# A hybrid transformer block on one core: batch 1's tokens are normalized and turned during batch 0's output product, and tokens and output weights lie elsewhere

## The edit

`Wo` for batch 0 goes into `WoT_A`, a tensor of 32 KB per partition at the address where `QS` lies; for batch 1 it stays over `a_XT`. `a_XL` moves from `a_S` to `a_D`. For batch 0, SyncE fetches `Wo` after the last step's `pv_full`, and four token tiles of batch 1 after the last step's `u_ready`; the other four tiles and the weights are issued among the fetches of `a_EX`. DVE normalizes four tiles around the last two calls of `finalize`, and the other four each behind the two additions of an output tile. PE turns four tiles before the output product, and one ahead of each of the output tiles 1 to 4. The writes to `QS` and `KS` for batch 1's first group wait for `o_full`. Two constants pass through `a_S` instead of `a_D`.

```diff
@@ -139,6 +139,8 @@
 
             eng.sem_inc(s0["apart"], 1)
 
+        with nc.sbuf_tensor("WoT_A", [P, KT, SEQ], F32) as a_WoT0:
+            pass
         with ExitStack() as of_a:
             def sb_a(name, shape, dt=F32):
                 return of_a.enter_context(nc.sbuf_tensor(name, shape, dt))
@@ -150,7 +152,8 @@
             a_arena = sb_a("a_arena", [P, A_ARENA])
         a_take = carve(a_arena)
         a_XT = a_take(KT, SEQ)
-        a_WoT = a_XT
+
+        a_WoT = [a_WoT0, a_XT]
         a_W = a_take(KT, P)
         a_Wkv = a_take(KT, 2 * HD)
         a_NX, a_SH = a_take(SEQ), a_take(SEQ)
@@ -158,9 +161,9 @@
         a_COS, a_SIN = a_take(SEQ), a_take(SEQ)
         a_KCOS, a_KSIN = a_take(SEQ // 4), a_take(SEQ // 4)
         a_S = a_take(2, 9 * HG * P)
-        a_XL = a_S.rearrange("p s n -> p (s n)")[:, 0:4 * DM].rearrange("p (t n) -> p t n", t=4)
         a_OTs = a_S.rearrange("p s n -> p (s n)")[:, 0:NG * SEQ].rearrange("p (t g n) -> p t g n", t=NT, g=NG)
         a_D = a_take(9 * HG * P)
+        a_XL = a_D[:, 0:4 * DM].rearrange("p (t n) -> p t n", t=4)
         a_V = a_take(2, NT, HD)
         a_PT = a_take(9, 512)
         a_EX = a_PT.rearrange("p t n -> p (t n)")[:, 0:4 * DM].rearrange("p (t n) -> p t n", t=4)
@@ -294,14 +297,13 @@
                     sp.dma_start(ot_d[K // 4 % NG][:, i * P:i * P + P], a_OTst[:, K % 2, j, :]).then_inc(a["ot_st"][K % 2], 16)
 
             for b in range(BATCH):
-                if b:
-                    sp.wait_ge(a["o_full"], 16 * b)
-                for t in range(4):
-                    x_tile(b, t)
-                weights(b * NG)
-                for t in range(4, NT):
-                    x_tile(b, t)
-                weights(b * NG + 1)
+                if b == 0:
+                    for t in range(4):
+                        x_tile(b, t)
+                    weights(b * NG)
+                    for t in range(4, NT):
+                        x_tile(b, t)
+                    weights(b * NG + 1)
                 for it in range(b * NG, b * NG + NG):
                     for b4 in range(4):
                         K = 4 * it + b4
@@ -310,11 +312,21 @@
                         if b4 == 2 and it % NG + 2 < NG:
                             weights(it + 2)
                 last = 4 * NG * (b + 1) - 1
-                sp.wait_ge(a["pj_full"], AT_PJ["p", b * NG + NG - 1, 3] + 1)
-                for kt in range(KT):
-                    sp.dma_start(a_WoT[:, kt, :], I["a_wo"][kt * P:kt * P + P, :]).then_inc(a["wo"], 16)
+                more = b + 1 < BATCH
+                if not more:
+                    sp.wait_ge(a["pj_full"], AT_PJ["p", b * NG + NG - 1, 3] + 1)
+                    for kt in range(KT):
+                        sp.dma_start(a_WoT[b][:, kt, :], I["a_wo"][kt * P:kt * P + P, :]).then_inc(a["wo"], 16)
                 store_o(last - 2)
+                if more:
+                    sp.wait_ge(a["u_ready"], last + 1)
+                    for t in range(4):
+                        x_tile(b + 1, t)
                 store_o(last - 1)
+                if more:
+                    sp.wait_ge(a["pv_full"], last + 1)
+                    for kt in range(KT):
+                        sp.dma_start(a_WoT[b][:, kt, :], I["a_wo"][kt * P:kt * P + P, :]).then_inc(a["wo"], 16)
                 store_o(last)
                 for c in range(2):
                     sp.wait_ge(a["ot_st"][c], 16 * 4 * NG * (b + 1))
@@ -330,6 +342,12 @@
                         if t >= 4:
                             sp.wait_ge(a["out"][t % 4], 16 * (2 * b + 1))
                         sp.dma_start(a_EX[:, t % 4, :], x_in[b * SEQ + t * P:b * SEQ + t * P + P, :]).then_inc(a["xo"][t % 4], 16)
+                    if more and t == 0:
+                        weights(b * NG + NG)
+                    if more and 4 <= t + 4 < NT:
+                        x_tile(b + 1, t + 4)
+                if more:
+                    weights(b * NG + NG + 1)
                 for k in range(4):
                     sp.wait_ge(a["out"][k], 16 * (2 * b + 2))
 
@@ -479,8 +497,9 @@
 
             for b in range(BATCH):
                 K0, K1 = 4 * NG * b, 4 * NG * (b + 1)
-                for t in range(NT):
-                    transposes(b, t)
+                if b == 0:
+                    for t in range(NT):
+                        transposes(b, t)
                 for k in range(2):
                     pe.wait_ge(a["st_free"], AT_ST["x", b, NT - 1, k] + 1)
                 for m in range(4):
@@ -515,15 +534,21 @@
                         for n in range(9):
                             row_sums(K - 2, n)
                 pe.wait_ge(a["s_free"], AT_S["flag", K1 - 1] + 1)
+                more = b + 1 < BATCH
+                if more:
+                    for t in range(4):
+                        transposes(b + 1, t)
                 pe.wait_ge(a["wo"], 16 * KT * (b + 1))
                 for t in range(NT):
+                    if more and t and t + 3 < NT:
+                        transposes(b + 1, t + 3)
                     pe.wait_ge(a["ot_in"][t], 16 * (b + 1))
                     for c in range(2):
                         n = 16 * b + 2 * t + c
                         if n >= 2:
                             pe.wait_ge(a["o_free"], n - 1)
                         for kt in range(KT):
-                            ins = pe.matmul(bank[:, n % 2, :], a_OTs[:, t, kt, :], a_WoT[:, kt, c * 512:c * 512 + 512],
+                            ins = pe.matmul(bank[:, n % 2, :], a_OTs[:, t, kt, :], a_WoT[b][:, kt, c * 512:c * 512 + 512],
                                             start=(kt == 0), stop=(kt == KT - 1))
                         ins.then_inc(a["o_full"], 1)
 
@@ -651,7 +676,9 @@
 
             def low_halves(it, m):
                 x, sh = ((a_NX, a_SH), (a_KX, a_KSH))[m]
-                if it >= 2:
+                if it and it % NG == 0:
+                    dve.wait_ge(a["o_full"], 16 * (it // NG))
+                elif it >= 2:
                     dve.wait_ge(a["pv_full"], 4 * (it - 1))
                 for h in range(HG):
                     rows = slice(HD * h, HD * h + HD)
@@ -816,11 +843,12 @@
             dve.wait_ge(a["tab"], 80)
             for b in range(BATCH):
                 K0, K1 = 4 * NG * b, 4 * NG * (b + 1)
-                stats(b, 0)
-                for t in range(NT):
-                    if t + 1 < NT:
-                        stats(b, t + 1)
-                    norm(b, t)
+                if b == 0:
+                    stats(b, 0)
+                    for t in range(NT):
+                        if t + 1 < NT:
+                            stats(b, t + 1)
+                        norm(b, t)
                 for m in range(2):
                     rope(b * NG, m)
                     low_halves(b * NG, m)
@@ -867,8 +895,20 @@
                 top(K, 0, 8)
                 choose(K)
                 repair(K)
+                more = b + 1 < BATCH
+                if more:
+                    stats(b + 1, 0)
+                    stats(b + 1, 1)
+                    norm(b + 1, 0)
                 finalize(K - 1)
+                if more:
+                    norm(b + 1, 1)
+                    stats(b + 1, 2)
+                    stats(b + 1, 3)
+                    norm(b + 1, 2)
                 finalize(K)
+                if more:
+                    norm(b + 1, 3)
                 for t in range(NT):
                     dve.wait_ge(a["xo"][t % 4], 16 * (2 * b + t // 4 + 1))
                     for c in range(2):
@@ -876,6 +916,9 @@
                         dve.wait_ge(a["o_full"], n + 1)
                         x = a_EX[:, t % 4, c * 512:c * 512 + 512]
                         dve.tensor_tensor(x, x, bank[:, n % 2, :], ALU.add).then_inc(a["o_free"], 1)
+                    if more and t + 4 < NT:
+                        stats(b + 1, t + 4)
+                        norm(b + 1, t + 4)
 
         def counted_before(K):
             return 4 * sum(len(columns(k)) for k in range(K))
@@ -902,7 +945,9 @@
             def stack_high(it, m):
                 x = (a_SH, a_KSH)[m]
                 pool.wait_ge(a["roped"][m], it + 1)
-                if it >= 2:
+                if it and it % NG == 0:
+                    pool.wait_ge(a["o_full"], 16 * (it // NG))
+                elif it >= 2:
                     pool.wait_ge(a["pv_full"], 4 * (it - 1))
                 for n in range(2 * HG):
                     h, r = n // 2, (0, (2, 1)[m])[n % 2]
@@ -1885,10 +1930,10 @@
 
         @block.sync
         def _(sp):
-            sp.dma_start(a_D[:, P:2 * P], ident_d).then_inc(s0["const"], 16)
+            sp.dma_start(a_S[:, 0, P:2 * P], ident_d).then_inc(s0["const"], 16)
             sp.dma_start(ones[:, :], future_d).then_inc(s0["const"], 16)
             sp.dma_start(iota[:, :], iota_d).then_inc(s0["const"], 16)
-            sp.dma_start(a_D[:, 0:P], futureT_d).then_inc(s0["const"], 16)
```

(5 more changed lines are left out.)

## The program it belongs to

```python
x = x + attn_a(layernorm(x), Wq, Wk, Wv, Wo)   # the layer of the change: x is (2, 1024, 1024)
x = x + ffn(layernorm(x), ...)
x = x + attn_b(layernorm(x), ...)
x = x + ffn(layernorm(x), ...)

def attn_a(h, Wq, Wk, Wv, Wo):                 # 32 query heads, 8 key/value heads, 32 wide
    q, k = rope(h @ Wq.T), rope(h @ Wk.T)
    v = h @ Wv.T
    draft = q @ k.T + causal
    keep = the 128 largest of each row of draft
    attn = softmax(draft / sqrt(32), over keep alone)
    return (attn @ v) @ Wo.T
```

## Baseline

| what | value |
|---|---|
| time, median of 3 runs | 6310.04 us (6307.89 to 6311.04) |
| the profiled execution | 6314.88 us, its span 6312.9 us |
| granted TensorE clock, mean | 0.781 |
| busy | PE 74%, DVE 64%, ACT 40%, POOL 15% |
| granted clock from 1732 to 1739 us, and from 1739 to 1753 us | 0.53 and 1.00 |
| moved by DMA | 190.41 MB, mean 30 GB/s |
| fetch of 512 KB of `Wo`, issue to landing | 7.5 us (median, page) |
| fetch of 512 KB of `ot`, issue to landing | 7.4 us (median, page) |

### One profiled run, no edit

How to read it: one execution, slowest core, us unless ns; L and a number is a source line. 1 busy time by engine, 2 the same in 40 slices (tenths; PEclk the granted TensorE clock), 3 DMA queues, 4 the chain that set the end, 5 groups by cost and what they waited for, 6 DMA issues and landing times. The chain is left out here.

```text
span 6312.9 us, 78091 instructions
## 1 busy us (share of the span) xinstructions
PE 4653.1 (74%) x29040; PEld 2635.8 (42%) x29040; DVE 4067.9 (64%) x9147; ACT 2519.2 (40%) x5615; POOL 968.8 (15%) x713
## 2 busy tenths in 40 slices
PE   5615676666685666767757698589998889998698
PEld 2303333333343333333433354456553556553354
DVE  6899888889727889888884212576663376662212
ACT  3605666666505666666662000133332133332000
POOL 1101110111001011111010000343340243330000
PEclk7656666666686666666668898689999889999899
DMA  1000000000120000000003201100003100002201
GB/s 47 9 0 9 9 9 4 9 9 4 44 100 11 4 9 9 9 9 10 4 4 97 101 0 54 56 22 19 24 26 115 37 22 19 22 17 95 105 0 53
DMA packets 120562, 190.41 MB, mean 30 GB/s; under 512 B 28595, under 2 KB 78387, under 8 KB 120181
## 3 DMA queue, kind: packets, MB, share of 16 engines
q1 hardware_dynamic: 120180, 185.50, 8.7%
HBM read 135.13 MB, written 50.33 MB: 29 GB/s over the span
## 5 line engine op out<-in xcount | busy, mean ns | idle before, releaser
L578 ACT ACTIVATE junk<-a_arena 128x1024 bf16<-128x1024 f32 (+6 forms) x1792 | 1458.3, 816 | 383.9 <-DVE a_arena L730 350.7
L402 PE MATMUL bank<-KS,QS 96*128 96x512 f32 (+2 forms) x704 | 343.0, 570 | 544.0 <-DVE a_arena L670 270.0
L444 PE MATMUL bank<-QS,KS 97*128 97x512 f32 x576 | 403.7, 701 | 294.2 <-ACT a_arena L586 294.2
L1455 DVE TENSOR_REDUCE b_arena<-bank 128x1 f32<-128x512 f32 (+3 forms) x768 | 408.2, 555 | 319.8 <-PE bank L1146 183.5
L586 ACT ACTIVATE a_arena<-bank 128x512 f32<-128x512 f32 x576 | 327.6, 591 | 608.3 <-PE bank L449 519.8
L1342 ACT ACTIVATE b_arena<-bank 128x512 f32<-128x512 f32 (+3 forms) x768 | 339.6, 490 | 515.1 <-PE bank L1174 266.9
L469 PE MATMUL bank<-a_arena 128*32 128x128 f32 x4608 | 335.5, 403 | 238.4 <-DVE a_arena L812 236.0
L1693 PE MATMUL bank<-arena 128*128 128x512 f32 x1024 | 487.9, 599 | 25.2 <-ACT arena L1757 25.2
L1535 POOL CAST QK_B<-b_arena 32x1024 fp32r<-32x1024 f32 x256 | 418.5, 1635 | 558.0 <-DVE b_arena L1438 523.3
L922 POOL TENSOR_TENSOR a_arena<-a_arena,halves 128x4 f32<-128x4 f32 (+1 forms) x64 | 117.9, 1842 | 2501.9 <-DVE a_arena L688 2501.9
L670 DVE TENSOR_SCALAR_CACHE_REDUCE a_arena<-bank 128x1024 f32<-128x1024 f32 (+6 forms) x448 | 356.3, 823 | 112.0 <-PE bank L403 84.2
(11 more groups left out here) (237 smaller groups left out, 8743.8 us busy)
## 6 DMA issues: line engine op xcount, KB each, us to landing
b_arena<-in_b_w SPq DMA_DIRECT2D x48, 512.0 KB, 3.5
a_arena<-n_L_attn_a_hidden_states SPq DMA_DIRECT2D x32, 512.0 KB, 3.7
arena<-x SPq DMA_DIRECT2D x32, 512.0 KB, 12.8
b_arena<-x SPq DMA_DIRECT2D x32, 512.0 KB, 4.2
a_arena<-in_a_wq SPq DMA_DIRECT2D x16, 512.0 KB, 3.5
ot<-a_arena SPq DMA_DIRECT2D x128, 64.0 KB, 1.7
a_arena<-in_a_wo SPq DMA_DIRECT2D x16, 512.0 KB, 7.5
a_arena<-ot SPq DMA_DIRECT2D x16, 512.0 KB, 7.4
```

The costliest lines, as they stand in the source:

```text
L402: pe.matmul(dst[:, c:c + w], q, keys[:, c:c + w], start=True, stop=(c + w < n))
L444: pe.matmul(dst.rearrange("p (h n) -> p h n", h=HG), a_KS[0:97, par, kt * P:kt * P + P], a_QS[0:97, par, :, i * P:i * P + P], start=True, ...
L578: act.activation(a_junk[:, m % 2, 0:n], a_S[:, K % 2, where], ACT.Sign, bias=a_t[:, K % 2, k, x:x + 1], scale=-1.0, accum_out=a_acc[:, K % ...
L1455: dve.tensor_reduce(mxp[:, p, x:x + 1], S_bank[:, n % 2, 0:w], mybir.AxisListType.X, ALU.max).then_inc(q["s_free"], 1)
```

## A guess before measuring

One serial stretch sets the time: batch 0's last attention step, outputs' fetch, output product, batch 1's normalizing and turning. -36.7 + 8 + 8 + 28 + 6 = about +14 us, so 6325 us, range 6309 to 6338.

## Measured

Change in run time: +0.29%.

The changed kernel takes 6327.52 us (median of 8 runs, 6321.05 to 6333.80) against 6309.57 us before (8 runs, 6307.89 to 6311.55): 18 us more, a ratio of 1.0029 with a 95% interval of 1.0018 to 1.0040. It is slower by a little under 0.3%. The profiled execution after took 6327.13 us, with a span of 6325.3 us; its mean clock is 0.782 (0.781 before), and the busy time of the engines hardly moves (PE 4661.8 us, 4653.1 before; DVE 4067.0, 4067.9 before), with the same number of instructions (PE 29040, DVE 9147). So no work was added: what changed is the waiting, and with it the clock, around the end of batch 0.

What follows compares the result with a forecast made beforehand.

Steps and rivals of the forecast that it cites:

- The gap of 36.7 us on PE: Between batch 0's output product and batch 1's projections: removed, since every tile is turned before the product ends; -36.7 us.
- DVE handles fetched tiles ahead of a division: Before finalize for the last step but one: two fetched tiles handled, one normalized, while PE's last attention step waits; +8 us.
- 4 MB of output weights now go ahead of the last store: After batch 0's last attention step: the outputs' fetch waits for Wo and the last store, about 12 us instead of 4.5; +8.
- Four times PE stands still in the product: Ahead of output tiles 1 to 4: PE waits about 5 us for each tile, then turns for 2; +28 us.
- Two restarts of the product at half clock: In the output product: idle PE comes back at half clock, 3.3 us lost each time, two counted; +6 us.
- The other side, about 6300 us: Early tiles land during DVE's last repair and four restarts cost no clock: about 6300 us; faster by over 0.2%: 0.10.

## Afterwards

### Why the prediction was right

The change made the kernel slower, 6327.5 us against 6309.6, where 6325 us was predicted, and **the main cause is order, not work**: the turned tiles were put on PE right behind the additions that their norms wait for, and batch 1's first tiles on DVE ahead of a division that PE's last attention step waits for. With these two orders alone changed the kernel took 6281.9 us, 45.6 us less than the changed kernel and 0.45% less than before the change, with the same work and the same memory. A third delay, the fetch of the output weights ahead of the last store, cost about 8 us.

- *The gap of 36.7 us on PE between batch 0's output product and batch 1's first projection goes.* Right. After the change the projection starts as the last product ends.
- *DVE handles fetched tiles ahead of a division that holds up PE's last attention step, 8 us.* Right: the division came 7.3 us later. Ahead of it DVE stood idle for 4.21 us, since a tile could be fetched only after DVE's last repair, and then worked 5 us on the tiles. With the division put first the kernel took 6313.5 us, 14 us less than the changed kernel; that includes the clock of the next point.
- *Left out of the sum: what that wait does to the clock.* PE stood for 7.4 us, and then the whole last attention step ran at a granted clock of 0.50 to 0.63 and took 14.8 us instead of 9.3, 5.5 us more. With the division first the same step ran at 1.00 and took 9.3. The prediction counted lost clock in the product alone; here its sum was short.
- *4 MB of output weights now go ahead of the last store, and the fetch of the outputs waits for both, 8 us.* Right: from the end of the attention to that fetch it is 13.0 us instead of 4.5. With only an eighth of the weights fetched it is 6.0, and the kernel took 6319.2 us, 8.4 us less.
- *Four times PE stands still in the product until a token tile has had its addition, statistics, power and norm, about 5 us, and turns it for 2, 28 us.* Right: four waits of 4.85 us and turns of 1.5 to 1.8 us before the product goes on, 26.2 us.
- *Two restarts of the product at half clock, 6 us.* The size was about right, the count wrong. All four turns took 1.7 to 2.0 us as recorded, against 1.04 where PE had not stood, and the first three output tiles behind them lost 0.8 to 2.2 us each (14.5 to 15.9 us, against 13.7 for an undisturbed one). The pieces of the product take 118.2 us together, 5.1 more than the product in one piece before. With the turns one output tile later there was no wait, and the product with its turns took 115.2 us instead of 144.4; the kernel took 6301.2 us. The Trainium skill (TensorE: Matmul & The Clock Gate, "HAM oscillation — how this bites in real kernels") tells of a kernel that pays the clock's return again after each wait for data; the trace agrees, with a granted clock of 0.50 over the first of these turns (1776 to 1778 us).
- *The other side, about 6300 us: the early tiles land while DVE is still in its last repair, and the restarts cost no clock.* The first could not come about, since the fetch of these tiles waits for the end of that repair, and the restarts cost 5 us. Nor does 6300 us follow from the prediction's own terms: the sum without these two, 8 and 6 us, gives about 6309 us.

The terms as predicted add up to 13.3 us, called about +14, and the same stretch shows +15.9: the slow clock of the attention step, which was left out, added 5.5 us, and the waits, turns and restarts in the product came out about 3 us below their estimate. The mechanism was right; that the number came within 3 us of the measured one is in part luck, since these two errors have opposite signs.

### What to carry to other kernels

When work is moved into a wait, look at what its first input depends on in the engine that runs it: in this kernel a piece that waits for the result of the step just before stopped everything behind it on its engine (four times 4.85 us), and one step of distance, here one output tile, was worth 26 us and turned a loss into a gain. Ahead of a short operation that another engine waits for, put no work that may itself wait for a transfer. And a tensor that is moved to memory that comes free late brings its fetch along: count what it costs where that fetch stands in front of stores and loads on the critical path (here about 8 us).

### What the runs showed of the hardware

That the clock stayed low under steady work was not expected. After 7.42 us of standing, batch 0's last attention step had PE recorded as busy for 5.00 of 5.00 us in two stretches on end, both at a granted clock of 0.50 (1.2 GHz), and it had 0.63 at its end (1733 to 1737.5 us); it took 14.8 us. In two altered kernels with the same wait (7.53 and 7.48 us) it took 14.7 us again. Without the wait, with the division put first, the same step ran at 1.00 throughout and took 9.3 us. The output product after 11.91 us of standing had 0.62 over its first 7 us and 1.00 after. What in the two kinds of work makes the difference no run here separates.
